# Attention probabilities: 32x32 blocks moved by DMA and transposed on VectorE, in place of TensorE transposes

**Profiler page.** The page is one execution under the profiler, slowest core; times in us unless marked ns, Lnnn a source line. Parts: engine busy times, 40 slices in busy tenths (PEclk is TensorE's granted clock), DMA queues, the critical chain, the costliest instruction groups (busy, mean ns, idle before and its releaser), DMA issues.

```text
span 939.2 us, 12061 instructions
## 1 busy us (share of the span) xinstructions
PE 908.8 (97%) x4406; PEld 757.9 (81%) x4406; DVE 439.2 (47%) x921; ACT 244.8 (26%) x543; POOL 17.3 (2%) x28
## 2 busy tenths in 40 slices
PE   2879999999999999999999999999999999999997
PEld 2778888888888888888888888888888888888886
DVE  6685333345534444444454544444443444444442
ACT  0684222243222122222122122122222222222222
POOL 0110000000000000000000000000000000000000
PEclk9999999999999999999999999999999999999999
DMA  9930003000313233332110211112120111112200
GB/s 356 422 129 1 1 0 134 0 0 0 112 68 132 90 114 134 134 112 93 75 35 1 89 68 68 45 68 68 68 68 23 67 67 67 45 67 68 68 23 23
DMA packets 21106, 75.17 MB, mean 80 GB/s; under 512 B 3024, under 2 KB 3024, under 8 KB 14928
## 3 DMA queue, kind: packets, MB, share of 16 engines
q1 hardware_dynamic: 21072, 74.72, 22.1%
HBM read 66.33 MB, written 8.39 MB: 80 GB/s over the span
## 4 chain that ended last, share of the span: by engine, by line
PE 94%; DMA 3%; SPq 2%; ACT 1%; DVE 0%; issue 0%; DVEq 0%; ACTq 0%
PE bank L217 28%; PE bank L219 28%; PE bank L218 28%; PE bank L385 3%; PE bank L478 3%; DMA S<-in_adj 3%; SPq L227 2%; PE bank L308 1%; PE bank L319 1%; PE bank L397 1%; ACT S L568 0%; SPq L229 0%; PE bank L327 0%; PE bank L328 0%; DVE G_lo L811 0%
## 5 line engine op out<-in xcount | busy, mean ns | idle before, releaser
L559 ACT ACTIVATE ring_hi<-bank 128x512 fp32r<-128x512 f32 x128 | 74.9, 598 | 394.6 <-PE bank L385 160.3
L737 DVE TENSOR_TENSOR ring_lo<-bank,ring_hi 128x512 fp32r<-128x512 f32 x128 | 86.9, 689 | 180.6 <-ACT ring_hi L559 180.6
L217 PE MATMUL bank<-U,ring_hi 128*128 128x512 f32 x256 | 105.6, 412 | 0.0
L217 PE MATMUL bank<-G_hi,ring_hi 128*128 128x512 f32 x256 | 100.3, 392 | 4.8 <-DVE G_lo L811 4.8
L217 PE MATMUL bank<-V,ring_hi 128*128 128x512 f32 x256 | 102.8, 402 | 0.0
L217 PE MATMUL bank<-HT,q_T 128*128 128x512 f32 x256 | 101.0, 395 | 0.0
L219 PE MATMUL bank<-U,ring_lo 128*128 128x512 f32 x256 | 100.6, 393 | 0.0
L218 PE MATMUL bank<-G_lo,ring_hi 128*128 128x512 f32 x256 | 100.3, 392 | 0.0
L219 PE MATMUL bank<-G_hi,ring_lo 128*128 128x512 f32 x256 | 100.2, 391 | 0.0
L219 PE MATMUL bank<-V,ring_lo 128*128 128x512 f32 x256 | 100.1, 391 | 0.0
L218 PE MATMUL bank<-U,ring_hi 128*128 128x512 f32 x256 | 100.1, 391 | 0.0
(11 more groups left out here) (127 smaller groups left out, 1321.1 us busy)
## 6 DMA issues: line engine op xcount, KB each, us to landing
S<-in_adj SPq DMA_DIRECT2D x16, 1024.0 KB, 20.9
A_row<-in_adj SPq DMA_DIRECT2D x16, 1024.0 KB, 5.3
adj_row<-in_adj SPq DMA_DIRECT2D x15, 1024.0 KB, 4.8
H<-in_x SPq DMA_DIRECT2D x4, 1024.0 KB, 13.8
x_in<-in_x SPq DMA_DIRECT2D x16, 256.0 KB, 5.5
x_scratch<-x_out SPq DMA_DIRECT2D x16, 256.0 KB, 5.6
x_in<-x_scratch SPq DMA_DIRECT2D x16, 256.0 KB, 2.7
x<-x_out SPq DMA_DIRECT2D x16, 256.0 KB, 2.0
```

Source lines behind the costliest of these rows:

```text
L217: nc.tensor.matmul(pe_out, hi_l, hi_r, start=first, stop=False)
L559: nc.scalar.activation(ring_hi[q % 2][:, :, :], TB[q % 2][:, :].rearrange("p (k n) -> p k n", k=QT), ACT.Copy).then_inc(hi_ready, 1)
L737: nc.vector.tensor_tensor(ring_lo[q % 2][:, :, :], TB[q % 2][:, :].rearrange("p (k n) -> p k n", k=QT), ring_hi[q % 2][:, :, :].bitcast(f3 ...
```

**Starting point.**

- time, median of 3: 941.38 us
- span of the profiled execution (its own time): 939.2 us
- PE busy: 908.8 us, 97%
- DVE busy: 439.2 us, 47%
- ACT busy: 244.8 us, 26%
- granted TensorE clock: full in every fortieth of the span
- chain that ended last: PE 94%, DMA 3%, SPq 2%, ACT 1%
- first matmul of the scores of tile 0: 522.75 us
- adjacency loads of two neighbouring tiles, issued: 570.20 and 593.84 us, so 23.64 us a tile

**Computes.**

```python
h = jnp.maximum(_layernorm(x), 0.0)                  # x: 2048 x 512, adj: 2048 x 2048, fp32
S = (adj + adj.T) * 0.5 + eye(2048)
d = sum(S, 1) ** -0.5
x = x + (adj @ (d[:, None] * S * d[None, :])) @ h
h = jnp.maximum(_layernorm(x), 0.0)
q, k, v = h @ W_q.T + b_q, h @ W_k.T + b_k, h @ W_v.T + b_v
z = (q @ k.T) / sqrt(512) * adj
z = jnp.where(z == 0.0, -10000.0, z)
out = x + relu(softmax(z, axis=1) @ v)
```

**Modification.** The probabilities are no longer transposed by TensorE. When the exponential of a tile is done, SyncE issues 16 DMAs inside SBUF. Each moves 32 partitions x 512 elements (64 KB) of the row tile to the tile `P_blk`, so that the four groups of 32 rows lie beside each other on 32 partitions for every quarter of the keys. When all 16 have landed, VectorE transposes 32x32 blocks with four instructions of 128 x 512, which read every 16th element; the result `P_T` lies in SBUF. ScalarE and VectorE split it as before. A partition of one of the 16 transposed blocks then holds the key p*16+k, where it held k*128+p. V is brought to the same order: its matmuls take their weights from HT with a step of 16 elements, and for that wait until all of HT is there. Three orders change with it. The q of the first four tiles is formed before V. VectorE does the transposes of tile t ahead of the scores of tile t+1, and all four score banks of t+1 stand together. Where q of the next group is formed, its `q_hi` follows the exponential of t+1 and its `q_lo` follows the row maximum of t+1. The adjacency rows are loaded into the buffer of the probabilities, once its blocks have been moved.

```diff
@@ -70,7 +70,9 @@
     x_out = at("x_out", [P, 2, D], f32, REG_G + 52 * KB)
     normed = at("normed", [P, 2, D], f32, REG_G + 56 * KB)
 
-    adj_row = at("adj_row", [P, N], f32, REG_G + 32 * KB)
+
+
+    P_blk = at("P_blk", [P, 4, D], f32, REG_G + 32 * KB)
     prob = [at("prob0", [P, N], f32, REG_G + 40 * KB), at("prob1", [P, N], f32, REG_G + 56 * KB)]
     q_T = at("q_T", [P, 2, DT, D], f32r, REG_G)
 
...
@@ -263,8 +268,8 @@
             for j in range(2):
                 sp.wait_ge(x1_stored[j], 16 * NT // 2)
 
-            def adj_load(i):
-                sp.dma_start(adj_row[:, :], adj[ds(i * P, P), :]).then_inc(adj_in, 16)
+            def adj_load(i, j):
+                sp.dma_start(prob[j][:, :], adj[ds(i * P, P), :]).then_inc(adj_in[j], 16)
 
             def x1_load(i, j):
                 sp.dma_start(x_in[:, j, :], x1_dram[ds(i * P, P), :]).then_inc(x1_in[j], 16)
@@ -273,21 +278,42 @@
                 sp.wait_ge(out_ready, i + 1)
                 sp.dma_start(out[ds(i * P, P), :], x_out[:, j, :]).then_inc(out_stored[j], 16)
 
+            def blocks(t, j):
+                sp.wait_ge(prob_ready, t + 1)
+                for b in range(4):
+                    for g in range(4):
+                        sp.dma_start(P_blk[32 * b:32 * b + 32, g, :], prob[j][32 * g:32 * g + 32, b * D:(b + 1) * D])\
+                            .then_inc(blk_in[j], 16)
+
+            def after_blocks(t, j):
+                sp.wait_ge(blk_in[j], 256 * (t // 2 + 1) if isinstance(t, int) else 128 * (t - j) + 256)
+                adj_load(t + 2, j)
+
+            def rows_out(t, j):
+                out_store(t, j)
+                if not isinstance(t, int) or t < NT - 2:
+                    x1_load(t + 2, j)
+
             x1_load(0, 0)
             x1_load(1, 1)
             sp.wait_ge(v_done, NT)
-            adj_load(0)
-
-            sp.dma_start(prob[1][:, :], adj[P:2 * P, :]).then_inc(adj1_in, 16)
-            with sp.Fori(0, NT // 2 - 1) as i:
+            adj_load(0, 0)
+            adj_load(1, 1)
+            blocks(0, 0)
+            after_blocks(0, 0)
+            blocks(1, 1)
+            after_blocks(1, 1)
+            rows_out(0, 0)
+            with sp.Fori(1, NT // 2 - 1) as i:
                 for j in range(2):
                     t = 2 * i + j
-                    sp.wait_ge(s_ready, NQ * t + 2 * NQ)
-                    adj_load(t + 2)
-                    out_store(t, j)
-                    x1_load(t + 2, j)
+                    blocks(t, j)
+                    after_blocks(t, j)
+                    rows_out(t - 1, 1 - j)
             for t in range(NT - 2, NT):
-                out_store(t, t % 2)
+                blocks(t, t % 2)
+                rows_out(t - 1, 1 - t % 2)
+            rows_out(NT - 1, 1)
             for j in range(2):
                 sp.wait_ge(out_stored[j], 16 * NT // 2)
 
@@ -442,14 +468,14 @@
 
 
             def v_tile(t):
-                pe.wait_ge(hT_lo, t + 1)
+                pe.wait_ge(hT_lo, NT)
                 if t < 2:
                     pe.wait_ge(x1_ready, NT - 1 + t)
                 else:
                     pe.wait_ge(vsum_ready, t - 1)
                 for a in range(DT):
-                    rows = slice(t * P, (t + 1) * P)
-                    last = three(Y[t % 2][:, :], HT[:, a, rows], HT[:, DT + a, rows],
+                    hi, lo = (HT[:, a + half, :].rearrange("p (k c) -> p c k", c=NT)[:, t, :] for half in (0, DT))
+                    last = three(Y[t % 2][:, :], hi, lo,
                                  WvT[:, 0, a, :], WvT[:, 1, a, :], a == 0, a == DT - 1)
                 last.then_inc(v_done, 1)
 
...
@@ -493,35 +513,21 @@
                 if not final:
                     if r == QT - 1:
                         pe.wait_ge(qt_lo, DT * g + 2 * DT)
-                    for n in range(NQ - 1):
+                    for n in range(NQ):
                         z_bank(t + 1, (r + 1) % QT, n)
-                pe.wait_ge(prob_ready, t + 1)
-                if not (first_group and r == 0):
-                    pe.wait_ge(lo_ready, NQ * t + RING3)
-                transpose_p(j, 0)
-                transpose_p(j, 1)
-                if not final:
-                    z_bank(t + 1, (r + 1) % QT, NQ - 1)
-                q_next = r == QT - 2 and not last_group
-                if q_next:
-                    pe.wait_ge(lo_ready, NQ * t + RING3 + 2)
+                if r == QT - 2 and not last_group:
                     q_group(g + 1)
                 if not (first_group and r < 2):
                     pe.wait_ge(relu_ready, t - 1)
                 for q in range(NQ):
 
                     pe.wait_ge(lo_ready, NQ * t + RING3 + q + 1)
-                    if q < NQ - 2:
-                        if q_next:
-                            pe.wait_ge(qt_lo, DT * g + 2 * DT - 1 + q)
-                        transpose_p(j, q + 2)
                     pv(t, j, q)
 
+            pe.wait_ge(hT_lo, QT)
+            q_group(0)
+            transpose_h(NT - 1, 1)
             for t in range(NT):
-                if t == 2:
-                    transpose_h(NT - 1, 1)
-                if t == NT - 2:
-                    q_group(0)
                 v_tile(t)
             pe.wait_ge(qt_lo, DT)
             for n in range(NQ):
@@ -551,6 +557,11 @@
                     act.wait_ge(ring_used, n - 1)
                 nc.scalar.activation(ring_hi[m][:, :, :], S[:, QT * q:QT * q + QT, m * P:(m + 1) * P],
                                      ACT.Copy).then_inc(hi_ready, 1)
+
+            def p_hi(t, q):
+                act.wait_ge(pt_ready, NQ * t + q + 1)
+                act.wait_ge(ring_used, NQ * t + RING3 + q - 1)
+                nc.scalar.activation(ring_hi[q % 2][:, :, :], P_T[q % 2][:, :, :], ACT.Copy).then_inc(hi_ready, 1)
 
             def t_hi(m, ring0, q):
 
@@ -667,11 +678,9 @@
                     nc.scalar.activation(q_T[:, 0, a, :], TB[a % 2][:, :], ACT.Identity,
                                          bias=qbias[:, a:a + 1]).then_inc(qt_hi, 1)
 
+            q_hi(0)
+            h_hi(NT - 1, 1)
             for t in range(NT):
-                if t == 2:
-                    h_hi(NT - 1, 1)
-                if t == NT - 2:
-                    q_hi(0)
                 act.wait_ge(vsum_ready, t + 1)
                 nc.scalar.activation(V[:, 0, t, :], x_out[:, t % 2, :], ACT.Copy).then_inc(v_hi_ready, 1)
 
@@ -692,18 +701,19 @@
             def phase3(g, r, first_group, last_group):
                 t, j = QT * g + r, r % 2
                 final = last_group and r == QT - 1
-                if not (first_group and r == 0) and not final:
+                q_next = r == QT - 2 and not last_group
+                if not (first_group and r == 0):
                     relu(t - 1, 1 - j)
-                t_hi(t, RING3, 0)
-                t_hi(t, RING3, 1)
-                if final:
-                    relu(t - 1, 1 - j)
-                if r == QT - 2 and not last_group:
-                    q_hi(g + 1)
-                t_hi(t, RING3, 2)
-                t_hi(t, RING3, 3)
+                p_hi(t, 0)
+                p_hi(t, 1)
+                if not q_next:
+                    p_hi(t, 2)
                 if not final:
                     exps(t + 1, 1 - j)
+                if q_next:
+                    q_hi(g + 1)
+                    p_hi(t, 2)
+                p_hi(t, 3)
 
             exps(0, 0)
             for r in range(QT):
@@ -730,6 +740,21 @@
                 dve.wait_ge(hi_ready, n + 1)
                 nc.vector.tensor_tensor(ring_lo[m][:, :, :], S[:, QT * q:QT * q + QT, m * P:(m + 1) * P],
                                         ring_hi[m][:, :, :].bitcast(f32), ALU.subtract).then_inc(lo_ready, 1)
+
+            def p_blocks(t, q, j):
+                if q == 0:
+                    dve.wait_ge(blk_in[j], 256 * (t // 2 + 1) if isinstance(t, int) else 128 * (t - j) + 256)
+                if not isinstance(t, int) or NQ * t + q >= 2:
+                    dve.wait_ge(hi_ready, NQ * t + RING3 + q - 1)
+                    dve.wait_ge(lo_ready, NQ * t + RING3 + q - 1)
+
+                nc.vector.transpose(P_T[q % 2][:, :, :].rearrange("p c (g i) -> p g c i", g=4),
+                                    P_blk[:, :, :].rearrange("p g (k c) -> p g c k", c=NT)[:, :, QT * q:QT * q + QT, :]).then_inc(pt_ready, 1)
+
+            def p_lo(t, q):
+                dve.wait_ge(hi_ready, NQ * t + RING3 + q + 1)
+                nc.vector.tensor_tensor(ring_lo[q % 2][:, :, :], P_T[q % 2][:, :, :], ring_hi[q % 2][:, :, :].bitcast(f32),
+                                        ALU.subtract).then_inc(lo_ready, 1)
 
             def t_lo(m, ring0, q):
 
...
@@ -1004,15 +1027,9 @@
 
                 dve.wait_ge(z_done, NQ * t + n + 1)
                 if n == 0:
-                    if isinstance(t, int) and t < 2:
-                        dve.wait_ge((adj_in, adj1_in)[t], 16)
-                    else:
-                        dve.wait_ge(adj_in, 16 * t)
```

(40 more changed lines are left out.)

**Predicted.** The prediction took TensorE to bound the last stage before the change, and a ring across engines, 23.2 us a turn against 21.8, after it. It summed 941.4 - 28 saved + 34 lost = 947 us, range 920 to 985.

**Outcome.** New time over old: 1.0845, so slower.

The kernel now takes 1020.91 us (median of 4 runs, 1020.26 to 1021.42) against 940.92 us before; the ratio is 1.0845, with a 95% interval of 1.083 to 1.086. It is slower by 80 us, where 947 us was predicted.

A forecast was written before the change was run, and what follows sets the result against it.

The forecast's parts named there:

- 28 us of transposes: Last stage, TensorE: 256 transposes of 0.11 us each go away, 28 us in all, 1.8 of 23.64 us a tile.
- this ring: Last stage: scores, exponential, copies, block transposes, next scores; one turn 23.2 us against TensorE's 21.8, some 1.4 us behind a tile.
- each microsecond of a turn: Last stage: the forecast sum hangs on the ring's turn, each microsecond of it worth about 14 us.
- the price of the copies: In the ring: 16 issues 0.37 us apart, last landing 2.0 us after its issue, 7.6 us, plus 0.3 for semaphores.
- A smaller term: the block transposes: VectorE in the ring: four at 0.65 us each; with two low parts, reciprocal and residual addition 4.8 us.
- the fear of tens of microseconds: Slower strided block transposes or weights with a step of 16 would add tens of microseconds.
- against 34: Losses summed over the kernel: 18 where q is formed, 6 at the start, 8 at the end, 2 before V.
- 18 predicted: Where the next q is formed: low parts wait behind the row maximum, TensorE stalls roughly 6 us in each of three groups.
- the foreseen bubble: Before V: the last tile of HT leaves a bubble of 2 us.
- about 8 for the end: End of the last stage: only the matmuls of tile 14 hide tile 15, about 8 us lost.
- The strongest way to the other side: 64 KB copies issue and land faster or overlap more; turn below 21.8 us, time near 920 us; faster by over 0.2%: 0.37.

**Why the prediction was wrong.**

**The cause.** The change takes 28 us of transposes off TensorE, but makes the last stage wait for a ring that TensorE is not part of: masked scores of the next tile, row maximum, exponential, 16 copies, block transposes, and the next scores, since VectorE does the blocks of a tile ahead of the scores of the next one. A turn takes 28.0 us where 96 matmuls need 21.8. The largest part of the ring is that one engine issues 16 small copies one after another, 0.63 us apart: 11.7 us from the first issue to the last landing. With the same megabyte in 4 copies (the move to other partitions left out) it took 4.5 us, the turn 21.8 us and the kernel 929.4 us, below the kernel before in the same session (941.4). With half the bytes in 16 copies the kernel took 1021.5 us, the time of the change itself. So the number of issues costs the time, and the bytes do not.

**The mechanism was foreseen.** The prediction named this ring, counted its parts, and said that each microsecond of a turn is worth about 14 us. Measured were 12.5, twice: 1.1 us off the turn with transposes that read neighbouring elements gave 13.8 us, and 4.7 us off it with the copies issued by two engines gave 59. Twelve of the 15 turns follow the ring (the first and eleven ordinary ones). The three in which q is formed took 35.8 us each after the change, 35.0 with the quicker transposes and 36.2 with two issuing engines.

**The step that failed: the price of the copies.** The prediction took 16 issues 0.37 us apart and 2.0 us for the last, 7.6 us a turn. Measured were 11.7 us. The 2.0 us was right, though it was read from a store of rows to HBM. The 0.37 us came from two issues that load from HBM, and issues inside SBUF here last 0.59 us, 0.63 us apart. That is 4.1 us a turn, some 50 us at 12.5 each. A single pair of issues of another kind, multiplied by 15, carried the sum; the page showed no DMA within SBUF at all, and the range should have been wide on the upper side for that.

**A smaller term: the block transposes.** They were taken at 0.65 us from other instructions of VectorE of that size and took 1.05; with them this part of the turn was 6.0 us in place of 4.8. Reading every 16th element makes the difference: with neighbouring elements they took 0.71 us and the kernel 1007.1 us. This is what the section Memory Cachelines of the Trainium skill's page Advanced Engine Details and Errata says of SBUF, where it sees a penalty when every access falls on another line of 16 bytes; the trace agrees, since a step of 16 fp32 elements is 64 bytes and 0.71 us became 1.05. Weight loads with the same step went from 0.188 to 0.301 us, but lay under matmuls that now follow 0.238 us apart, so V cost only 2 us more, and the fear of tens of microseconds there was unfounded.

**Together** the turn was 28.0 us and not 23.2: 4.1 us more for the copies, 1.2 for the part with the block transposes, and 0.5 less for the scores and the exponential. At the measured 12.5 us each, 4.8 us are 60 of the 74 us between 947 and 1021. The other 14 lie outside the ring: with the copies issued by two engines, behind the high part, the turn was 23.3 us, almost the predicted one, and yet the kernel took 961.9 us. TensorE's waits there were near the forecast, 32.6 us (18.9 for low parts of the probabilities, 12.0 for q, 1.7 before V) against 34. What the sum had at nothing is the lower clock after each wait. TensorE was busy for 900.1 us in that kernel, where 908.8 before, less 28 for the transposes and plus 2 for V, are 883, so 17 us went to slower matmuls. Some 10 of them lay on the chain that ended last (22 us of matmuls 0.43 us apart, which at full clock take about half). These are estimates; no run changed the clock alone.

**Where TensorE stalls.** As predicted, it waits where the next q is formed, because the low parts of q stand behind the row maximum: 20.9 us in three waits, against 18 predicted. That the two numbers are close is luck. The 18 us were meant for a ring of 23.2 us; with a turn of 23.3 us, issued by two engines, these waits came to 12.0 us, and with 4 copies, in the same order of instructions, to 2.4. The 28.0 us ring made TensorE wait another 54.4 us for low parts of the probabilities. Before V there was the foreseen bubble, 1.7 us. Behind the last row maximum 5.9 us more were lost, where the prediction had about 8 for the end.

**The strongest way to the other side** was put as a turn below 21.8 us and a time near 920 us. With 4 copies in place of 16 the turn was just that and the time 929.4 us. The saving of 28 us on TensorE is real, and it shows as soon as the ring closes in time; with 16 copies, issued by one engine or by two, it did not.

**The clock was mostly an effect.** The mean granted clock fell to 0.955, because TensorE ran at the lower of its two clocks, 1.2 and not 2.4 GHz, after waits (kernel after, TensorE; HT with M_w forms q):

```profile
748.92 0.80 PE L222 MATMUL bank<-HT,M_w 128*128 x1 [6.37 <-DVE q_T L1006]
749.52 0.63 PE L223 MATMUL bank<-HT,M_w 128*128 x1
```

Behind a wait of 6.37 us for q, matmuls began 0.43 us apart, and some 5 us later again 0.23 us apart. Four such stretches lay on the chain that ended last, three where the next q is formed and one behind the last copies, 17 us together. At 0.23 us a step they would have taken about half, so the lower clock cost some 8 of the 80 us (an estimate). Within an ordinary turn it cost nothing, since TensorE was not in the ring and had waiting to spare, and with 4 copies, where TensorE hardly waited, the clock stood at 0.993.

**Splitting the issues** between two engines works, if nothing stands behind them. With 8 copies issued by ScalarE at once after the exponential, the copies landed in 6.9 us, yet the kernel took 1027.9 us, as the high part of the last quarter waited behind 5.3 us of issuing. There the lower clock did cost: the 12 matmuls of that quarter took 5.3 us in place of 2.7 and lay on the path. With the same 8 issues behind that high part it took 961.9 us. The Trainium skill, page DMA: Bandwidth & Descriptors, section Issuing engines are not separate DMA queues, says that starting DMAs from several engines saves only the sequencer's time to start them, which it calls usually small beside the DMA. The trace agrees with the first half. For this train of 16 the second did not hold: of 11.7 us, 9.5 were the distance from the first issue to the last.

The kernel with the split that works is still 2.1% slower than before the change. A turn of 23.3 us remains above 21.8, and the three turns in which q is formed take 36.0 to 36.6 us, where they took 34.8 before.

What is open: why an issue within SBUF takes 0.59 us and one from or to HBM 0.34 to 0.36. The size is not it (32, 64 and 256 KB took the same), nor is the number of partitions (32 or 128). No run told source from destination.

**What to carry to other kernels.**

When work is moved off the busiest engine onto a path of several engines and DMAs, follow that path until it closes on itself and compare one turn with what the busiest engine needs a turn; idle engines say nothing against such a ring. Count the issues, not the bytes, where one queue starts many small copies in a row, and take the price of an issue from one of the same kind, or give the range the room of a factor of two. Where the busiest engine is going to wait, price its slower clock behind the waits too. When issues go to a second engine, look at what stood behind them in its order: here the same eight issues made the kernel 7 us slower in one place and 59 us faster in another.

**What the runs showed of the hardware.**

An issue of a copy within SBUF took 0.59 to 0.60 us, with 32, 64 or 256 KB and 32 or 128 partitions, where one from or to HBM took 0.34 to 0.36 us in the same kernel. SyncE and ScalarE issued eight each side by side in 5.0 and 5.3 us; SyncE's median issue stayed at 0.59 us, as when it issued alone, and ScalarE's was 0.61 us, so SyncE was not slowed down (ScalarE alone was not measured). After waits of 4.1 and 6.4 us TensorE ran at its lower clock, with matmuls 0.43 us apart and not 0.23, for some 5 us. ScalarE's queue began to issue at 697.72 us while its activation of 0.62 us from 697.59 was still running. The block transpose of 128x512 fp32 on VectorE took 0.71 us from neighbouring elements and 1.05 us from every 16th.
